# State parts in two alternating buffers, and the column carried out by ScalarE, in a column scan on eight cores

## The edit

The state's parts move from a place per column (`state` with three parts) to `now`, two buffers that alternate by step; `state` keeps one fp32 value per column. VectorE adds column and convolution into the buffer of the next step and splits it there. ScalarE copies each new column from the buffer to `state` (forward) or, rescaled, to `out_sb` (back), between its norm and skip passes, which it now takes piece by piece along the steps; GpSimd adds only the skip. TensorE's waits count differently: one wait per step for a free bank in place of five, on one of two semaphores, and one semaphore per group of parts, both of which TensorE takes down by one again. In UNITS the bias product of bank 3 and the unit (2, 0) change places. TensorE's instructions are still written out, step by step.

```diff
@@ -60,7 +60,7 @@
     PARTS = 3
 
 
-    UNITS = ((0, None), (1, None), (2, None), (3, None), (2, 0), (3, 0), (1, 0), (0, 0), (0, 1), (4, None), (1, 1),
+    UNITS = ((0, None), (1, None), (2, None), (2, 0), (3, None), (3, 0), (1, 0), (0, 0), (0, 1), (4, None), (1, 1),
              (0, 2), (1, 2), (2, 1), (2, 2), (3, 1), (3, 2), (4, 1), (4, 2), (4, 0))
 
 
@@ -86,7 +86,8 @@
 
         x_sb = sb("x_sb", [P, CT, COLS, ROWS])
         other_sb = sb("other_sb", [P, CT, COLS, ROWS])
-        state = sb("state", [P, COLS, CT, PARTS, ROWS])
+        state = sb("state", [P, COLS, CT, ROWS])
+        now = sb("now", [P, 2, CT, PARTS, ROWS])
         out_sb = sb("out_sb", [P, COLS, CT, ROWS])
         w_raw = sb("w_raw", [P, CT, C])
         w_hi = sb("w_hi", [P, CT, C], fp16)
@@ -244,10 +245,11 @@
         bent_ready = sem("bent_ready")
         new_ready = sem("new_ready")
         rest_ready = sem("rest_ready")
-        state_ready = sem("state_ready")
-        first_unscaled = sem("first_unscaled")
+        parts_ready = [sem(f"parts_ready{j}") for j in range(len(GROUPS))]
+        banks_read = [sem(f"banks_read{b}") for b in range(2)]
+        first_ready = sem("first_ready")
+        carried = sem("carried")
         first_gated = sem("first_gated")
-        out_unscaled = sem("out_unscaled")
         out_ready = sem("out_ready")
         out_stored = sem("out_stored")
 
@@ -258,6 +260,7 @@
         OUT_GROUP = 4
         POOL_NORMS = 2
         NORM_PASSES = ((3, 8), (8, COLS))
+        NORM_STEPS = 4
         BIAS_LANES = tuple(32 * part for part in range(PARTS))
         ACT_PASSES = 1 + 2 * CT
 
@@ -283,8 +286,8 @@
         act_signs = signs_sb[:, :]
 
 
-        upper = state[:, :, :, :, :].rearrange("p w c s r -> p (w c s r)").bitcast(bf16)\
-            .rearrange("p (w c s r two) -> p w c s r two", w=COLS, c=CT, s=PARTS, two=2)
+        upper = now[:, :, :, :, :].rearrange("p b c s r -> p (b c s r)").bitcast(bf16)\
+            .rearrange("p (b c s r two) -> p b c s r two", b=2, c=CT, s=PARTS, two=2)
 
         def scan_column(i):
 
@@ -471,27 +474,20 @@
 
             pool.wait_ge(affine_ready, 2)
             for w in range(1, POOL_NORMS + 1):
-                pool.tensor_tensor(state[:, w, :, 0, :], x_sb[:, :, w, :], over_rows(g_scale), ALU.mult)\
+                pool.tensor_tensor(state[:, w, :, :], x_sb[:, :, w, :], over_rows(g_scale), ALU.mult)\
                     .then_inc(norm_scaled, 1)
                 pool.wait_ge(norm_scaled, w)
-                pool.tensor_tensor(state[:, w, :, 0, :], state[:, w, :, 0, :], over_rows(g_shift), ALU.add)\
+                pool.tensor_tensor(state[:, w, :, :], state[:, w, :, :], over_rows(g_shift), ALU.add)\
                     .then_inc(norm_ready, 1)
 
-            def unscaled(w, done):
-
-                return pool.tensor_scalar(out_sb[:, w, :, :], state[:, w, :, 0, :], state_scale[:, 0:1], 0.0,
-                                          ALU.mult, ALU.add).then_inc(done, 1)
-
 
             pool.wait_ge(skip_done, CT)
-            unscaled(0, first_unscaled)
-            pool.wait_ge(first_unscaled, 1)
+            pool.wait_ge(carried, 1)
             pool.tensor_tensor(out_sb[:, 0, :, :], out_sb[:, 0, :, :], x_sb[:, :, 0, :], ALU.add).then_inc(first_gated, 1)
-            for w in range(COLS - 1, 0, -1):
-
-                pool.wait_ge(state_ready, (2 * (COLS - 1) - w + 1) * len(GROUPS))
-                unscaled(w, out_unscaled)
-                pool.wait_ge(out_unscaled, COLS - w)
+            for i in range(COLS - 2, STEPS - 1):
+
+                w = scan_column(i)
+                pool.wait_ge(carried, i + 2)
                 pool.tensor_tensor(out_sb[:, w, :, :], out_sb[:, w, :, :], x_sb[:, :, w, :], ALU.add)\
                     .then_inc(out_ready, 1)
 
@@ -595,19 +591,39 @@
                 worked = work_until(WORK_UNTIL[layer][-1])
 
 
-            act.wait_ge(affine_ready, 2)
-            for first, end in NORM_PASSES:
-                for ct in range(CT):
-                    act.activation(state[:, first:end, ct, 0, :], x_sb[:, ct, first:end, :], ACT.Identity,
-                                   scale=g_scale[:, 0, ct:ct + 1], bias=g_shift[:, 0, ct:ct + 1])\
-                        .then_inc(late_norm_ready, 1)
-
-            act.wait_ge(state_ready, len(GROUPS))
-            act.wait_ge(norm_ready, POOL_NORMS)
-            act.wait_ge(late_norm_ready, CT * len(NORM_PASSES))
-            for ct in range(CT):
+            def normed(span, ct):
+
+                first, end = span
+                act.activation(state[:, first:end, ct, :], x_sb[:, ct, first:end, :], ACT.Identity,
+                               scale=g_scale[:, 0, ct:ct + 1], bias=g_shift[:, 0, ct:ct + 1])\
+                    .then_inc(late_norm_ready, 1)
+
+            def gated_skip(ct):
+
                 act.activation(x_sb[:, ct, :, :], x_sb[:, ct, :, :], ACT.Identity,
                                scale=a_scale[:, 0, ct:ct + 1], bias=a_shift[:, 0, ct:ct + 1]).then_inc(skip_done, 1)
+
+            act.wait_ge(affine_ready, 2)
+            for ct in range(CT):
+                normed(NORM_PASSES[0], ct)
+            act.wait_ge(first_ready, 1)
+            act.activation(out_sb[:, 0, :, :], now[:, 0, :, 0, :], ACT.Copy, scale=state_scale[:, 0:1]).then_inc(carried, 1)
+            for i in range(STEPS - 1):
+                w = scan_column(i)
+                act.wait_ge(new_ready, (i + 1) * len(GROUPS))
+                fresh = now[:, (i + 1) % 2, :, 0, :]
+                if i < COLS - 2:
+                    act.activation(state[:, w, :, :], fresh, ACT.Copy).then_inc(carried, 1)
+                else:
+                    act.activation(out_sb[:, w, :, :], fresh, ACT.Copy, scale=state_scale[:, 0:1]).then_inc(carried, 1)
+                if i < NORM_STEPS:
+                    for ct in range(i * CT // NORM_STEPS, (i + 1) * CT // NORM_STEPS):
+                        normed(NORM_PASSES[1], ct)
+                elif i < NORM_STEPS + CT:
+                    if i == NORM_STEPS:
+                        act.wait_ge(norm_ready, POOL_NORMS)
+                        act.wait_ge(late_norm_ready, CT * len(NORM_PASSES))
+                    gated_skip(i - NORM_STEPS)
 
 
         @block.tensor
@@ -707,44 +723,45 @@
             def bias_products(q):
 
                 flat = "p c s r -> p (c s r)"
-                pe.matmul(by_slot(q).rearrange(flat), bias_parts[:, :], bias_places[:, BANKS[q], :, :].rearrange(flat),
-                          start=True, stop=False)
-
-            def unit_products(i, q, j, last_j):
-                w = scan_column(i - 1) if i > 0 else 0
+                return pe.matmul(by_slot(q).rearrange(flat), bias_parts[:, :],
+                                 bias_places[:, BANKS[q], :, :].rearrange(flat), start=True, stop=False)
+
+            def unit_products(b, q, j, last_j, taken):
                 for o in range(BANKS[q].start, BANKS[q].stop):
                     lanes = slice(o * P, (o + 1) * P)
                     for k in range(GROUPS[j].start, GROUPS[j].stop):
-                        parts = upper[:, w, k, :, :, 1].rearrange("p s r -> p (s r)")
+                        parts = upper[:, b, k, :, :, 1].rearrange("p s r -> p (s r)")
                         ends = (j, o, k) == (last_j, BANKS[q].stop - 1, GROUPS[j].stop - 1)
-                        pe.matmul(out_tile(q, o), w_hi[:, k, lanes], parts, start=False, stop=False)
+                        first = pe.matmul(out_tile(q, o), w_hi[:, k, lanes], parts, start=False, stop=False)
+                        if taken is not None:
+                            first.then_inc(taken, -1)
+                            taken = None
                         last = pe.matmul(out_tile(q, o), w_lo[:, k, lanes], parts, start=False, stop=ends)
                 return last
 
 
             ends_with = {q: [j for p, j in UNITS if p == q][-1] for q in range(len(BANKS))}
             pe.wait_ge(bias_split, 3 * PARTS)
-            for i in range(STEPS):
-                waited = set()
-                for q, j in UNITS:
-                    if j is None:
-                        if i > 0:
-
-                            pe.wait_ge(y_ready, (i - 1) * len(BANKS) + q + 1)
-                        else:
-
-                            pe.wait_ge(affine_ready, 1)
-                        bias_products(q)
-                        continue
-                    if j not in waited:
-
-                        pe.wait_ge(state_ready, i * len(GROUPS) + j + 1)
+            pe.wait_ge(w_lo_done, CT)
+            pe.wait_ge(affine_ready, 1)
+            for _ in range(STEPS // 2):
+                for b in range(2):
+                    waited = set()
+                    for q, j in UNITS:
+                        if j is None:
+                            if q == 0:
+                                pe.wait_ge(banks_read[b], 1)
+                            product = bias_products(q)
+                            if q == 0:
```

(55 more changed lines are left out.)

## The program it belongs to

```python
x = x + _L0_conv_ref(_gn(x), ...)      # gate from mean, maximum, deviation and a median
x = x + _L1_conv_ref(_gn(x), ...)
x = x + _L2_conv_ref(_gn(x), ...)
x = x + _L3_conv_ref(_gn(x), ...)      # the scan

def _L3_conv_ref(feature, conv_w, conv_b, prelu_a):
    Wc = conv_w[:, :, 0, 4]                                   # 1024 x 1024
    def step(prev, x_i):
        y = jnp.einsum('oc,nch->noh', Wc, prev) + conv_b[None, :, None]
        y = jnp.where(y >= 0, y, prelu_a * y)
        cur = y + x_i
        return (cur, cur)
    x = jnp.moveaxis(feature, 3, 0)
    _, fwd_rest = jax.lax.scan(step, x[0], x[1:])
    fl = jnp.concatenate([x[0:1], fwd_rest], axis=0)
    _, bwd_rest = jax.lax.scan(step, fl[-1], fl[:-1], reverse=True)
    out = jnp.concatenate([bwd_rest, fl[-1:]], axis=0)
    return jnp.moveaxis(out, 0, 3)
```

## The kernel as it stood

| what | before |
|---|---|
| time, median of 3 runs (lowest to highest) | 331.15 us (328.92 to 332.6) |
| profiled execution, its time | 332.34 us |
| its span on core 0, the slowest | 330.4 us |
| spans of the 8 cores | 321.4 to 330.4 us |
| TensorE matmul busy on core 0 | 282.1 us, 85% |
| VectorE busy | 246.8 us, 75% |
| ScalarE busy | 64.1 us, 19% |
| GpSimd busy | 67.8 us, 21% |
| granted TensorE clock, mean | 0.979 |

### Its profile

The page is one execution under the profiler, slowest core; times in us unless marked ns, Lnnn a source line. Parts: engine busy times, 40 slices in busy tenths (PEclk is TensorE's granted clock), DMA queues, the critical chain, the costliest instruction groups (busy, mean ns, idle before and its releaser), DMA issues.

```text
span 330.4 us, 18938 instructions; the slowest of 8 cores (321.4 to 330.4 us)
## 1 busy us (share of the span) xinstructions
PE 282.1 (85%) x8558; PEld 249.7 (76%) x8558; DVE 246.8 (75%) x1330; ACT 64.1 (19%) x155; POOL 67.8 (21%) x150
## 2 busy tenths in 40 slices
PE   5559884875899988888888889998999899999886
PEld 5444341432599988888888889998999899999885
DVE  2565688688787877777777778787788778877776
ACT  5555848484591000000000000000000000000000
POOL 7451326227401000000000000122222222222121
PEclk9996999799899999999999999999999999999999
DMA  7998000000000000000000000001001010101011
GB/s 185 264 292 282 6 1 2 0 1 0 2 5 6 4 5 4 4 5 4 4 6 5 4 4 5 6 4 37 22 19 35 5 36 6 37 4 38 4 37 34
DMA packets 5312, 11.76 MB, mean 36 GB/s; under 512 B 1112, under 2 KB 1264, under 8 KB 5232
## 3 DMA queue, kind: packets, MB, share of 16 engines
q1 hardware_dynamic: 5232, 10.56, 10.5%
HBM read 8.46 MB, written 2.10 MB: 32 GB/s over the span
## 4 chain that ended last, share of the span: by engine, by line
PE 73%; DVE 10%; issue 8%; SPq 3%; DMA 3%; ACT 2%; POOL 0%; DVEq 0%; POOLq 0%; ACTq 0%
PE ps_out L721 32%; PE ps_out L720 31%; PE ps_out L618 4%; PE ps_out L710 4%; DMA other_sb<-x_other 3%; SPq L308 2%; ACT signs_sb L563 1%; SPq L309 1%; DVE cube L1053 1%; PE ps_values L664 1%; DVE spread L1045 1%; DVE rstd L770 1%; DVE cube L1072 1%; DVE below_flags L1011 1%; PE ps_out L634 1%
## 5 line engine op out<-in xcount | busy, mean ns | idle before, releaser
L720 PE MATMUL ps_out<-state,w_hi 128*128 128x48 bf16 x3968 | 218.4, 183 | 10.5 <-issue 9.4
L721 PE MATMUL ps_out<-state,w_lo 128*128 128x48 bf16 x3968 | 217.6, 183 | 8.2 <-issue 7.9
L721 PEld LDWEIGHTS ps_out<-state,w_lo 128*128 128x128 f16 x3968 | 207.5, 96 | 12.0 <-issue 11.3
L720 PEld LDWEIGHTS ps_out<-state,w_hi 128*128 128x128 f16 x3968 | 207.3, 95 | 12.1 <-issue 9.7
L1104 DVE TENSOR_REDUCE y<-ps_out 128x16 f32<-128x48 f32 x310 | 72.3, 235 | 49.4 <-PE ps_out L721 48.1
L1091 DVE TENSOR_TENSOR state<-state 128x32 f32<-128x32 f32 (+1 forms) x368 | 73.0, 198 | 4.3
L482 POOL TENSOR_SCALAR out_sb<-state,state_scale 128x128 f32<-128x128 f32 x32 | 12.0, 376 | 208.8 <-DVE state L1091 197.1
L1110 DVE SCALAR_TENSOR_TENSOR bent<-y,slope 128x48 f32<-128x48 f32 x186 | 49.0, 264 | 2.3
L1127 DVE SCALAR_TENSOR_TENSOR state<-bent,w_unit,state 128x48 f32<-128x48 f32 x183 | 48.1, 263 | 0.0
L618 PE MATMUL ps_out<-ones_bf 128*128 128x512 bf16 x136 | 38.4, 423 | 0.0
L710 PE MATMUL ps_out<-bias_places,bias_parts 128*128 128x48 bf16 x310 | 31.2, 195 | 0.8 <-DVE y L1104 0.6
(11 more groups left out here) (199 smaller groups left out, 186.3 us busy)
## 6 DMA issues: line engine op xcount, KB each, us to landing
w_raw<-w_t SPq DMA_DIRECT2D x8, 512.0 KB, 13.5
x_sb<-x_own SPq DMA_DIRECT2D x8, 256.0 KB, 7.3
other_sb<-x_other SPq DMA_DIRECT2D x8, 256.0 KB, 7.9
out_cols<-out_sb SPq DMA_DIRECT2D x7, 256.0 KB, 2.3
out_cols<-out_sb SPq DMA_DIRECT2D x1, 192.0 KB, 1.9
params<-gates SPq DMA_DIRECT2D x1, 60.0 KB, 6.1
bias_rows<-conv_bias SPq DMA_DIRECT2D x3, 4.0 KB
out_cols<-out_sb SPq DMA_DIRECT2D x1, 48.0 KB, 1.5
```

What stands on the lines that cost most here:

```text
L720: pe.matmul(out_tile(q, o), w_hi[:, k, lanes], parts, start=False, stop=False)
L721: last = pe.matmul(out_tile(q, o), w_lo[:, k, lanes], parts, start=False, stop=ends)
```

## Measured

Run time went up by 4.1%.

The changed kernel takes 343.7 us, median of 4 runs (343.35 to 345.53), beside 330.54 us for the kernel before: 1.0406 times as long, interval 1.0346 to 1.0467. It is slower by 4%, some 13 us. Some executions are slower by some per cent on the cores of one die; each ratio and interval here is of the fast executions alone and need not be the quotient of the two medians beside it.

What follows compares the result with a forecast made beforehand. The prediction took TensorE to bound the 62-step scan. From 331.15 us it took 0.1 us off for an earlier start and added 0.4 us for TensorE's earlier request for group 0, giving 331.4 us, range 326.5 to 334.5.

Steps and rivals of the forecast that it cites:

- the semaphore decrements: On TensorE in the scan: it loses four of five bank waits and gains decrements, at no visible cost.
- the order of the units: At a step's first unit: TensorE asks for group 0 earlier; up to 0.05 us a step, at most 1.5, taken as 0.4.
- The issue pauses: TensorE's idle time on issue in the scan, 9.4 + 7.9 us; 17 us to remain with the unchanged matmul stream.
- the row: Profile of a step's start before the change: four bias products began at 201.98, the first unit at 202.14, 0.16 us in all.
- GpSimd's smaller part: GpSimd's rescale removed, 32 of 376 ns, 12.0 us in all; off the path, since GpSimd waited 208.8 us ahead of those.
- ScalarE's copies: One small copy per column between norm and skip passes; a step lasts 3.9 us, and VectorE needs a copy a step later.
- The way to a faster kernel that the prediction named: TensorE smoother or issue holes falling elsewhere: a quarter of 17.3 us goes, to 327 us; faster by over 1% had chance 0.2.

## Afterwards

### Why the prediction was wrong

The prediction was no change, 331.4 us within 326.5 to 334.5. The kernel took 343.7 us, 4% more.

**The main cause is four wait instructions of their own in each step on TensorE, and the step that failed is the one that gave the semaphore decrements no cost.** The prediction said that TensorE loses four of five bank waits and gains decrements "at no cost that I can see". But a matmul that both waited for a semaphore and took it down became two instructions: a semaphore instruction, 51 ns in the trace, and the matmul behind it. There are 248 of them in 62 steps; 248 x 51 ns is 12.6 us. With each decrement moved to the next matmul, so that the wait went back into the weight load and the decrements stayed, the ratio to the kernel before fell from 1.0406 to 1.0106, and with the old order of units as well to 0.9961 (0.9929 to 0.9993). And the kernel before, given 248 such instructions and nothing else of the change, became slower by 2.7% (1.4 to 4.0) or 3.5% (2.2 to 4.7), depending on which of two waits they held.

**They cost in two ways.** The one for group 0 lies between VectorE's third part and the first matmul of the next step: from the part's end to the matmul 0.15 us in place of 0.06. At the first units the scan lost 4.5 us more (some 6 without one wait of the first step that has moved out of it), of which 2.0 are due to the order of the units (below). The other way is the queue itself, 6.1 us more at the pauses. The 248 instructions cost as much when they held a wait that had been satisfied long ago (ratio 1.0346, and no more time lost at the first units): TensorE then paused longer once in each 256 instructions, 34.7 us in sum in place of 24.1. Counted by the scan, one cost 45 to 54 ns, close to the 51 ns that it lasts: 11.1 us for 248 added to the kernel before, 12.9 us for the 248 of the change in the old order of units, and 10.0 us for 186 that were left when only group 0's was taken away. The medians of the runs spread wider, 29 to 60 ns for the same three (11.2, 14.8 and 5.4 us), and the scans come from one execution each (237.9, 234.6 and 233.3 us in the three kernels without these instructions), so some 50 ns is a size and not a fixed price.

**The pauses go with the loading of instructions.** In the kernel before and in the one with 248 waits that wait for nothing, each pause over 0.1 us on cores 4 to 7 ended some 1.4 us (1.25 to 1.55 in nine of ten) after a packet of 16,384 bytes of the instruction queue had landed, and the next packet began 1.2 to 1.3 us, on average, after TensorE had gone on. From the end of one pause to the end of the next, 256 instructions, took 3.68 us in the first and 3.79 us in the second: the packet began 0.09 us later and took 0.05 us longer. As an estimate from these figures, 16492 and 16740 instructions are 64.4 turns of 3.68 us and 65.4 of 3.79, or 237 and 248 us, the two scans as measured. So some 3.6 us of the 11 are nearly one more block of 256 to load, and the rest is that each turn is longer. That TensorE waits there for the next block is read from this order of events; why the packet begins later was not tested.

**The issue pauses were taken as fixed.** The prediction carried 17 us of them over, since the matmul stream didn't change. The matmuls didn't, the instruction stream did: 17.3 us became 22.7 us on core 0. These pauses were the warning that issue, not the matmul array, held the scan, and they were read as a constant.

**The order of the units was the right term and sized too small.** TensorE's earlier request for group 0 was put at up to 0.05 us a step, in half of the steps, at most 1.5 us, and 0.4 us in the sum. The prediction took the 0.16 us from the first of four bias products to the unit as their own time; by the usual distances they take 0.134 us, so the row already held a wait. Beyond the usual distance the new order lost 1.9 us more at the first units than the old one without the extra instructions (2.7 and 0.8 us), and 2.0 us more with them (6.7 and 4.7 us). What this is worth in time stays open: the old order put back alone won nothing (ratio 1.0476); together with the moved decrements the medians differ by 1.4%, which the two traces' scans don't show.

**What held.** GpSimd's smaller part, ScalarE's copies and the two buffers lie off the path: with only these left the kernel ran at 0.9961 of the time before. The way to a faster kernel that the prediction named, a smoother TensorE with fewer bank waits, shows there as at most 0.7%.

About 2 of the 13 us lie outside the scan. Some 1.2 to 1.5 us of them only changed sides: the kernel before waits at the first unit of the scan's first step, and the changed one ahead of its first bias product. The scan's start also differs from core to core in each kernel (80.4 to 86.8 us before, 82.4 to 89.1 after, 80.3 to 88.0 in the kernel before with the extra waits); whether the change has a further part in that was not measured.

### What to carry to other kernels

Count the instructions of the engine that bounds the kernel, not only its matmuls: the head of the page gave 308 more, and the busy line left most of them unexplained. Where issue pauses are visible on the bounding engine, price each added semaphore instruction at about its full length (51 ns here), waiting or not. Let one matmul wait and another take the semaphore down, or count upwards, and keep to one wait for each matmul.

### What the runs showed of the hardware

TensorE paused once in each 256 instructions all through the scan, by 0.40 us on average in the kernel before (24.1 us over 61 pauses, cores 4 to 7), by 0.50 us in the changed one (30.2 us over 61), and by 0.55 us in the kernel before with four extra semaphore instructions a step that wait for nothing (34.7 us over 63). Each pause over 0.1 us ended some 1.4 us after a packet of the instruction queue had landed, there and in the kernel whose extra instructions wait for nothing. The page's line of that queue (packets, MB, share of 16 engines) for the kernel before gives 16.4 KB a packet and about one packet a pause:

```profile
q8 instruction: 66, 1.08, 1.3%
```

The Trainium skill, "Runtime: NRT & Kernel Launch", section "Instruction fetch mechanics", says that an engine's code is refilled in 16 KiB blocks of 256 instructions and that crossing a block's end is mostly hidden; this trace agrees on the block, and differs on the cost, which was a tenth of the scan.

A semaphore instruction whose wait was satisfied long ago still cost some 45 ns of the kernel's time (11.1 us of the scan and 11.2 us of the median for 248). The Trainium skill, "PSUM — Partial Sum Buffer", section "Engine vs sequencer instructions", says that semaphore operations run on the sequencer itself and not in the engine's datapath; that the loss appears in issue pauses and not in the matmuls' own durations (183 ns before and after) agrees with it.
